# The residual input of the recurrent layers: added by GpSimd instead of by a second transposing pass of TensorE

### Which function is being tuned?

```python
def _mingru(x, Wz, bz, Wh, bh):
    z = sigmoid(einsum('bsi,hi->bsh', x, Wz) + bz)
    h_tilde = tanh(einsum('bsi,hi->bsh', x, Wh) + bh)
    a = clip(1.0 - z, CLAMP_LO, CLAMP_HI)
    return _linear_scan(a, z * h_tilde)

def _stack(x, Wz, bz, Wh, bh, gamma, beta):
    h = x
    for i in range(L):                       # L = 4
        h_new = _mingru(h, Wz[i], bz[i], Wh[i], bh[i])
        if i > 0:
            h_new = h_new + h                # layers 2 to 4: the layer's input is added
        h = _layernorm(h_new, gamma, beta)
    return h
# once forwards, once on the flipped sequence; then both are joined and multiplied by fusion_W
```

### Which lines change?

GpSimd gets a piece `res`, two per unit of layers 2 to 4 (one for each chunk): after that chunk's scan it adds `hs` onto `gh` in place, 128 partitions by 512 float32, and counts up a semaphore of its own. `m_turn` makes one transposing pass over `gh` per tile in all layers; in layers 2 to 4 it waits for both additions instead of for the scan. The table of orders is replaced for all four engines; of its new numbers the diff below shows those of the recurrent part (M). Buffers and banks are the same.

```diff
@@ TIMES (part M of each engine) @@
 "pe"
-        "M": {"z": (0.072, 1.118), "h": (0.374, 1.268), "turn": (2.675, 2.796), "back": (4.297, 4.362)},
+        "M": {"z": (0.086, 1.273), "h": (0.462, 1.412), "turn": (3.055, 3.095), "back": (4.489, 4.494)},
 "act"
-        "M": {"z": (0.202, 1.202), "h": (0.823, 1.396), "a": (0.28, 1.338), "norm": (3.379, 3.405, 3.415, 3.5),
-              "back": (3.881, 4.188)},
+        "M": {"z": (0.37, 1.139), "h": (0.877, 1.574), "a": (0.382, 1.434), "norm": (3.578, 3.68, 3.76, 3.925),
+              "back": (4.701, 4.75)},
 "dve"
-        "M": {"nb": 1.783, "clip": 1.867, "scan": (1.88, 1.89), "stat": (2.86, 2.861, 2.862, 2.863), "mean": 2.898},
+        "M": {"nb": 2.109, "clip": 2.37, "scan": (2.634, 2.648), "stat": (3.168, 3.173, 3.237, 3.291), "mean": 3.654},
 "pool"
-        "M": {"mean": 2.872},
+        "M": {"mean": 3.975, "res": (2.357, 2.453)},
...
@@ events @@
+            ("res", UC - C * CHAINS, nc.gpsimd),
...
@@ GpSimd @@
+            def m_res(s, arg):
+                u, c = arg
+                if u < CHAINS:
+                    return
+
+                pool.wait_ge(M["scan"].sem, M["scan"].at(s, C * u + c))
+                nc.gpsimd.tensor_tensor(gh[:, u % 2, c], gh[:, u % 2, c], hs[:, u % CHAINS, c], ALU.add)\
+                    .then_inc(M["res"].sem, 1)
...
@@ TensorE, m_turn @@
-                pe.wait_ge(M["scan"].sem, M["scan"].at(s, C * u + C - 1))
-                terms = (gh[:, u % 2], hs[:, u % CHAINS])[:1 if u < CHAINS else 2]
+                if u < CHAINS:
+                    pe.wait_ge(M["scan"].sem, M["scan"].at(s, C * u + C - 1))
+                else:
+                    pe.wait_ge(M["res"].sem, M["res"].at(s, C * (u - CHAINS) + C - 1))
                 free(("tu", t), (M["n"], s, NT * u + 2 * t + 1))
                 for j in (2 * t, 2 * t + 1):
                     for c in range(C):
-                        for n, term in enumerate(terms):
-                            last = nc.tensor.matmul(tu[t][:, (j % 2) * D + c * P:(j % 2) * D + (c + 1) * P],
-                                                    term[:, c, j * P:(j + 1) * P], eye[:, :], is_transpose=True,
-                                                    start=n == 0, stop=n == len(terms) - 1)
+                        last = nc.tensor.transpose(tu[t][:, (j % 2) * D + c * P:(j % 2) * D + (c + 1) * P],
+                                                   gh[:, u % 2, c, j * P:(j + 1) * P], eye[:, :])
                 last.then_inc(M["t"].sem, 1)
```

More of the change, by code:

```diff
@@ L94 @@
     "pe": {
-        "A": {"t1": 1.727, "qk": 2.464, "v": 3.104, "t2": 13.396, "w1": 15.526, "w2": 16.582, "t3": 20.194,
-              "ffn": 21.031, "t4": 23.164},
-        "M": {"z": (0.072, 1.118), "h": (0.374, 1.268), "turn": (2.675, 2.796), "back": (4.297, 4.362)},
[L98 to L102, removed]
+        "A": {"t1": 1.468, "qk": 2.655, "v": 2.929, "t2": 13.657, "w1": 15.706, "w2": 16.842, "t3": 20.141,
+              "ffn": 21.01, "t4": 25.331},
@@ new lines @@
+        "M": {"z": (0.086, 1.273), "h": (0.462, 1.412), "turn": (3.055, 3.095), "back": (4.489, 4.494)},
+        "S": {"fuse": ((31.81, 32.168, 32.244, 32.299), (36.241, 36.256, 36.298, 36.362)),
+              "f_t": ((34.452, 34.529), (47.845, 48.169)),
+              "f_g": ((36.716, 38.292, 39.203, 39.814, 40.308, 40.534, 42.201, 43.028), (48.805, 49.874, 51.591,
+             52.097, 52.633, 53.805, 55.13, 55.686)),
+              "f_o": ((43.483, 44.561, 45.753, 47.124), (57.041, 58.985, 60.222, 60.961))},
@@ L103 @@
     },
     "act": {
[3 rows of a table removed]
-              "back": (3.881, 4.188)},
[L109 to L112, removed]
[3 rows of a table added]
+              "back": (4.701, 4.75)},
+        "S": {"f_n": ((32.902, 32.907, 33.064, 33.321), (43.701, 43.775, 45.318, 45.605)),
+              "f_t": ((33.928, 34.845), (47.559, 48.181)),
+              "f_g": ((37.482, 38.476, 39.533, 40.186, 40.742, 41.347, 42.9, 43.114), (49.965, 50.233, 52.172,
+             52.598, 53.239, 54.151, 55.101, 56.355))},
@@ L113 @@
     },
     "dve": {
[3 rows of a table removed]
-        "M": {"nb": 1.783, "clip": 1.867, "scan": (1.88, 1.89), "stat": (2.86, 2.861, 2.862, 2.863), "mean": 2.898},
-        "S": {"ln1": (-54.145, -38.201), "x4": ((32.18, 32.184), (36.194, 36.269)), "f_ln": (32.412, 44.466),
-              "out": ((44.319, 45.399, 46.696, 47.696), (57.725, 58.631, 59.691, 60.691))},
[3 rows of a table added]
+        "M": {"nb": 2.109, "clip": 2.37, "scan": (2.634, 2.648), "stat": (3.168, 3.173, 3.237, 3.291), "mean": 3.654},
+        "S": {"ln1": (-53.329, -38.132), "x4": ((32.537, 32.725), (36.442, 36.517)), "f_ln": (32.758, 36.583),
+              "out": ((44.851, 45.94, 47.606, 47.978), (58.603, 59.562, 60.353, 60.848))},
@@ L121 @@
     },
     "pool": {
-        "A": {"kvg": (2.989, 3.05, 3.243, 3.906), "rmsa": 8.683, "rmsb": 12.343, "rmsc": 13.907, "mv2": 18.502,
-              "mv3": 21.074},
-        "M": {"mean": 2.872},
-        "S": {"ln1": (-54.51, -37.739), "keep": (0.373, 4.373, 8.355, 12.534, 16.68, 20.514, 24.368, 28.387),
-              "f_ln": (32.684, 44.752), "xb": (33.905, 46.023)},
+        "A": {"kvg": (4.106, 4.274, 4.312, 5.138), "rmsa": 9.822, "rmsb": 11.904, "rmsc": 15.787, "mv2": 18.075,
+              "mv3": 22.792},
@@ L128 @@
+        "M": {"mean": 3.975, "res": (2.357, 2.453)},
+        "S": {"ln1": (-50.954, -37.837), "keep": (0.367, 3.684, 7.24, 7.727, 14.594, 18.639, 24.935, 26.476),
+              "f_ln": (33.265, 43.764), "xb": (37.819, 46.699)},
     },
@@ L300, in build @@
             ("z", UC, nc.tensor), ("h", UC, nc.tensor), ("tz", UC, nc.scalar), ("th", UC, nc.scalar),
-            ("a", UC, nc.scalar), ("keep", NJ, nc.gpsimd), ("nb", UNITS, nc.vector), ("clip", UNITS, nc.vector), ("scan", UC, nc.vector),
+            ("a", UC, nc.scalar), ("keep", NJ, nc.gpsimd), ("nb", UNITS, nc.vector), ("clip", UNITS, nc.vector), ("scan", UC, nc.vector), ("res", UC - C * CHAINS, nc.gpsimd),
             ("t", UNITS * 2, nc.tensor), ("bn", UT, nc.vector),
@@ L464, in _ @@
             run_all(pool, "pool", {"ln1": a_ln1, "kvg": a_kvg, "rmsa": a_rmsa, "rmsb": a_rmsb, "rmsc": a_rmsc, "mv2": a_x2,
-                                   "mv3": a_x3, "keep": m_keep, "mean": m_mean, "f_ln": f_ln, "xb": f_xb})
+                                   "mv3": a_x3, "keep": m_keep, "res": m_res, "mean": m_mean, "f_ln": f_ln, "xb": f_xb})
         @block.scalar
```

### What does the profiler show before the change?

How to read it: one execution, slowest core, us unless ns; L and a number is a source line. 1 busy time by engine, 2 the same in 40 slices (tenths; PEclk the granted TensorE clock), 3 DMA queues, 4 the chain that set the end, 5 groups by cost and what they waited for, 6 DMA issues and landing times.

```text
span 4783.9 us, 68788 instructions
## 1 busy us (share of the span) xinstructions
PE 4451.6 (93%) x18178; PEld 2828.5 (59%) x18178; DVE 4322.7 (90%) x6809; ACT 3079.5 (64%) x5691; POOL 3419.5 (71%) x3620
## 2 busy tenths in 40 slices
PE   2678899999999999999999999999999999999998
PEld 1345566666666666666665666666566666656565
DVE  7999999999999999999999999999999999996442
ACT  1456676676666766666766667667676767676553
POOL 4887777777877778787777878777787777774111
PEclk7689999999999999999999999999999999999999
DMA  2000000000000000000000000000000000000000
GB/s 83 5 5 5 5 10 10 5 10 6 10 10 10 10 6 10 6 10 10 10 10 6 10 6 10 10 5 14 6 5 10 10 11 5 10 5 5 5 5 14
DMA packets 35694, 47.72 MB, mean 10 GB/s; under 512 B 1440, under 2 KB 34336, under 8 KB 34848
## 3 DMA queue, kind: packets, MB, share of 16 engines
q1 hardware_dynamic: 34368, 39.09, 2.4%
q10 hardware_dynamic: 864, 3.35, 0.2%
HBM read 25.66 MB, written 16.78 MB: 9 GB/s over the span
## 4 chain that ended last, share of the span: by engine, by line
PE 72%; DVE 11%; issue 7%; ACT 5%; POOL 3%; ACTq 0%; DMA 0%; DVEq 0%; SPq 0%; POOLq 0%
PE pz L1002 14%; PE ph L1002 13%; PE pf L936 9%; PE a L936 8%; PE pf L1058 8%; PE tu L1021 7%; PE tu L936 5%; PE tu L1032 4%; DVE wv L763 2%; POOL prod_g L413 2%; DVE prod L755 2%; PE a L929 2%; DVE gh L846 1%; PE a L967 1%; DVE gh L832 1%
## 5 line engine op out<-in xcount | busy, mean ns | idle before, releaser
L413 POOL TENSOR_TENSOR prod_g<-ve,qk 128x512 f32<-128x512 f32 x512 | 1008.2, 2000 | 41.6 <-DVE qk L714 38.5
L581 ACT ACTIVATE ga<-pz,bz_half 128x512 f32<-128x512 f32 x512 | 353.6, 691 | 595.8 <-PE pz L1002 595.7
L1002 PE MATMUL pz<-hs,wgru 128*128 128x512 f32 x1536 | 724.1, 594 | 0.0
L1002 PE MATMUL ph<-hs,wgru 128*128 128x512 f32 x1536 | 724.1, 594 | 0.0
L612 ACT ACTIVATE hs<-tu,cols 128x512 f32<-128x512 f32 x512 | 397.5, 779 | 475.2 <-PE tu L1032 474.9
L382 POOL TENSOR_TENSOR m_rs<-m_mv,consts 128x4 f32<-128x4 f32 x256 | 51.2, 200 | 876.8 <-DVE m_mv L860 876.8
L605 ACT ACTIVATE mn<-tu,m_rs 128x256 f32<-128x256 f32 x1024 | 535.6, 565 | 138.6 <-POOL m_rs L386 137.4
L846 DVE TENSOR_TENSOR_SCAN gh<-ga,gh 128x512 f32<-128x512 f32 x512 | 601.9, 1217 | 8.8
L755 DVE TENSOR_TENSOR prod<-qk,kv 128x2048 f32<-128x2048 f32 x256 | 597.2, 2333 | 4.5
L763 DVE TENSOR_REDUCE wv<-prod 128x128 f32<-128x2048 f32 x256 | 581.0, 2270 | 0.0
L378 POOL TENSOR_TENSOR r<-r,neg_half 128x16 f32<-128x16 f32 (+1 forms) x256 | 549.5, 2147 | 20.1
(11 more groups left out here) (118 smaller groups left out, 9383.0 us busy)
## 6 DMA issues: line engine op xcount, KB each, us to landing
xa<-in_x SPq DMA_DIRECT2D x32, 512.0 KB, 3.8
out_x<-xf SPq DMA_DIRECT2D x32, 512.0 KB, 2.9
wgru<-in_wgru SPq DMA_DIRECT2D x1, 4096.0 KB, 24.1
ff<-in_ff ACTq DMA_DIRECT2D x2, 1024.0 KB, 12.1
w12f<-in_w12f ACTq DMA_DIRECT2D x1, 768.0 KB, 7.2
wqkv<-in_wqkv SPq DMA_DIRECT2D x1, 768.0 KB, 14.7
wfuse<-in_wfuse SPq DMA_DIRECT2D x1, 512.0 KB, 22.4
rows<-in_rows ACTq DMA_DIRECT2D x1, 392.0 KB, 2.9
```

The source lines that it names most:

```text
L413: nc.gpsimd.tensor_tensor(first_d[:, d], v_dh[:, d].unsqueeze(2).broadcast_to([P, 2, HD, H]), k_eh.unsqueeze(1).broadcast_to([P, 2, HD, H] ...
L1002: last = nc.tensor.matmul(zh[z][:, :], wgru[:, w, z, i, c * P:(c + 1) * P], src[:, i], start=i == 0, stop=i == C - 1)
```

### How long did it take before?

| | before |
|---|---|
| median of 3 runs | 4782.1 us (4779.41 to 4785.07) |
| profiled execution | 4785.73 us, span 4783.9 us |
| mean granted TensorE clock | 0.967 of full speed |
| busy: TensorE (PE) | 4451.6 us, 93% |
| busy: VectorE (DVE) | 4322.7 us, 90% |
| busy: GpSimd (POOL) | 3419.5 us, 71% |
| busy: ScalarE (ACT) | 3079.5 us, 64% |
| chain of waits that ended last | PE 72%, DVE 11%, issue 7%, ACT 5%, POOL 3% |

### What happened to the run time?

Slower: a run takes 2.3% more time than it did.

| | before | after |
|---|---|---|
| median of 4 runs | 4783.59 us (4779.41 to 4791.34) | 4894.83 us (4889.37 to 4898.9) |
| span of the profiled execution | 4783.9 us | 4897.1 us |
| busy: TensorE | 4451.6 us | 4333.7 us |
| busy: VectorE | 4322.7 us | 4311.1 us |
| busy: GpSimd | 3419.5 us | 3725.8 us |

The kernel became slower: the ratio is 1.023, with a 95% interval of 1.0212 to 1.0248. It lies outside the predicted range, and on the other side of no change.

What follows compares the result with a forecast made beforehand. The prediction took VectorE, at 97% of a 276 us period per pair, as the bound after the change: 75 us over about 15 pairs plus 10 us in the drain, together 85 us, gave 4,697 us, range 4,620 to 4,810.

Steps and rivals of the forecast that it cites:

- The price of the transposes: TensorE's second pass: 1,536 transposing matmuls removed at 0.206 us each, 316 us in all, 20 us a pair of sequences.
- The time goes to VectorE, not to the end: Per pair of sequences, VectorE's work stays at 268 us while TensorE falls from 272 to 252, so VectorE sets the sum.
- VectorE at 97% of the period: Period of a pair falls from about 281 to 276 us; 5 us over about 15 pairs give 75 us.
- The price of an addition: GpSimd's addition of 128x512: 1.74 us, on a line through 1.20 us for 256 columns and 2.82 for 1,024.
- GpSimd's total: GpSimd's 216 us a pair plus 42 us of additions make 258 us a pair; additions 669 us in all.
- The drain: At the kernel's end TensorE stays the limit, 337 of 359 us; about a pair's transposes there give 10 us.
- The way to the other side: Additions cost 2.4 us, GpSimd needs 274 us a pair and becomes the limit, period 288 us: about 4,885 us; slower 0.25.

### Why was the prediction wrong?

**The main cause.** The kernel became slower (4783.6 to 4894.8 us, ratio 1.023) because the 384 additions take 638 us of GpSimd's time at a place where VectorE ends up waiting for it: VectorE's idle time grew by 125 us, 97 of them ahead of the statistics. With each addition cut from 512 to 64 columns, which leaves out the rest of the layer's input, and all else the same, the kernel took 4633.6 us, 261 us less. With each addition replaced by a power of 6 columns that takes GpSimd as long, it took 4904.9 us. So it is time in GpSimd's queue that costs, not the data, and not the wait for the scan, which is as long with narrow additions (465 us) as with full ones (472 us). The new orders are not to blame: with the two transposing passes and no additions they took 4737.7 us, 52 less than the old orders. The prediction had no term for them.

One rival is excluded in part only. GpSimd and VectorE hold each other up, so part of the cost could be collisions. The one that shows most clearly does not explain the loss: the first addition of a unit loses up to about 0.85 us beside VectorE's second scan, and it does so at full length, at 64 columns and as a power alike, so it is not what makes the 261 us. Elsewhere the changed kernel has 40 us more of VectorE's busy time than the one with narrow additions (4311.1 for 4270.6), and 107 us more in GpSimd's other instructions (3087 for 2980); what these are worth was not separated.

**The price of the transposes: mis-sized.** The prediction took 0.206 us for one from the busy time of the first pass's group and let 316 us of TensorE's work go. But the two passes alternate, one transpose right behind the other. In the timeline of the kernel before, the 16 of a half turn start from 2092.89 to 2094.52 us, 0.109 us apart. Both passes' records overlap, so the group's busy time holds time that the other pass shares. 1,536 at 0.109 us are 167 us; TensorE's busy time fell by 118. The forecast does not hang on this: at either price TensorE ends below VectorE's 268 us a pair.

**The time goes to VectorE, not to the end: right, and its size small.** The prediction said that VectorE's 268 us a pair stay, and they did (269). With the second pass left out and nothing put in its place, in the old orders, the kernel gained 28 us, 16 of them in the drain.

**VectorE at 97% of the period: this step failed.** The prediction let the period of a pair of sequences shrink from 281 to 276 us. It grew to 290, and VectorE fell to 92.7%. The prediction saw that the additions were one more handover, that GpSimd serves its queue in order and would be well filled, but charged for it only with 3% of idle time of VectorE. Nothing supported that figure: the kernel before had VectorE at 95% with GpSimd at 77%. With additions of 64 columns VectorE did reach 98%; the time of the full ones is what the 3% left out.

**The price of an addition: right, by luck.** 1.74 us were predicted, on a straight line through two other additions of GpSimd, and 1.68 measured. But an addition that nothing holds up takes 1.28 us (the median), and the mean is higher because the first of each unit runs beside VectorE's second scan and takes up to 2.12. The two prices on the line were held up as well: 1.20 us for 256 columns and 2.82 for 1,024 in the kernel before, 0.73 and 2.56 in the changed one, where the same line gives 1.34 for 512.

**GpSimd's total: wrong, and no safeguard.** GpSimd was to reach 258 us a pair, its old work and the additions; it reached 81% of 290 us, 236. Its other instructions took 332 us less than before over the whole kernel (3087 us, which is 3725.8 - 638.5, for 3419.5), and the new orders without additions show the same fall (3044.6 us). An engine at 81% looks as if it had room. It had not, because most of its idle time lies in waits for VectorE (136 of 178 us between 1913 and 2870 us), while VectorE waits for what GpSimd makes: the transposed tile through the addition, the key-value sums, the scales. Putting VectorE's statistics one piece later, so that it would have work instead of a wait, made the kernel 5060 us.

**My first explanation after the result fell too.** VectorE's new idle time is almost all ahead of the statistics, 147.7 to 244.8 us. It looked as if the way from scan through addition to turn was the cause. With the same additions written to a side buffer, and the turn waiting for the scan alone, the kernel still took 4868 us: VectorE's idle time stayed (573 us for 586) and moved to other places. The line that shows a wait says where the delay comes out, not what makes it.

**The drain: right in its number.** From GpSimd's last key-value piece, which started at 4317.1 us before and at 4441.1 after, to the end it was 466.8 us before and 456.0 after; 10 us less were predicted, 11 came. The 10 are half of what a pair's transposes cost at the prediction's own price (20 us), and they fit the 0.109 us (96 transposes, 10.5 us). With the second pass left out and no additions, in the old orders, the drain was 16 us shorter, so the change gave some 5 us of that back.

**The way to the other side.** The prediction named it with 4,885 us: GpSimd becomes the limit with additions of 2.4 us. The time was near that by luck, as the reason was right only in part: an addition took 1.68 us, and GpSimd set the pace (45% of the chain of waits that ended last) without being full.

What stays open: why the same load costs about as much when the additions neither wait for the scan nor feed the turn (4889 us). There VectorE's busy time rises by 252 us, against the same additions into a side buffer that still wait for the scan. That collisions take what the waits gave back is argued from these two totals. No run had the new orders with one pass and no additions at all, and none put work of the same length on GpSimd that reads nothing from SBUF. Whether another place in GpSimd's order, or additions in the old orders, would be cheaper was not tried.

### What carries over to other kernels?

Here work moved from an engine at 97% to one at 77%, and the kernel lost 111 us. Such a move pays only if the second engine has time where its results are wanted; GpSimd and VectorE wait for each other in queues with a fixed order, and a busy share of 81% was no room. Before such a move, make the moved instruction short (64 columns for 512) and see what the kernel would gain if it cost little: here 150 us, against a loss of 111 with it at full length. And take the price of a pipelined matmul from the spacing of starts in the timeline, not from the busy time of a group that alternates with another.

### What did the runs show of the hardware?

VectorE and GpSimd keep each other waiting, though their instructions work on different data. The rows give minimum, median and maximum in ns of the 384 instructions: the additions of the changed kernel, the narrow ones, and the powers.

```profile
L453 POOL TENSOR_TENSOR gh<-gh,hs x384: 1252/1284/2115, 360.5 to 4815.6; 128x512 f32<-128x512 f32 x192
...
L453 POOL TENSOR_TENSOR gh<-gh,hs x384: 314/325/1156, 360.0 to 4542.7; 128x64 f32<-128x64 f32 x192
...
L453 POOL TENSOR_TENSOR gh<-consts,neg_half x384: 1316/1330/2169, 358.7 to 4815.4; 128x6 f32<-128x6 f32 x192
```

All three lose about 0.85 us at most, whatever their length and their data. The long ones are the first of a unit, which start beside VectorE's second scan. In the changed kernel the two additions of one unit took 3.32 us, and they ended 2.28 us after that scan, where two take 2.57 us at the median: cutting a unit's addition in two pieces to start early gained 0.3 us there. The other way round, with the additions free to start at any time, a scan took 1.40 us in the mean, where it took 1.21 in the changed kernel, and up to 3.3. In the kernel before, with no such additions, a scan could also take 3.3 us; in the changed kernel, where GpSimd often stands waiting for the scan, none took over 1.23.

The Trainium skill's page "SBUF — State Buffer", section "Who interferes with whom", states that a VectorE instruction with two inputs in SBUF and a GpSimd instruction that reads SBUF shut each other out for a whole instruction, whichever began first, and that a reduction of VectorE never does. The trace agrees: with the additions free to start at any time, a product of VectorE (128x256, 0.39 us at its shortest) that began beside an addition took 1.26 us and ended 0.28 us after it, while VectorE's reductions of 128x2048 took 2.25 to 2.29 us in the changed kernel, and 2.27 in the mean in every kernel here.
